# First norm of an AdaLN block: scale by token rows, DMA transposes of fp16 halves, shift as a bias after the projections

## The diff under test

Rows `(x - mean) * (scale * (1 + ca))` are formed by VectorE with a row of 512 factors that a DMA has broadcast to all partitions. ScalarE multiplies them by the token's rstd into the high half, and VectorE forms the low half, both still in token rows (`h_rows`). One DMA transpose issued from SyncE's queue turns both halves, 1 MB, into `h1t`. The shift `sa` leaves `h`: its product with the three weights is computed once, by 96 small matmuls, and added as a bias where the projections' results are read. Tiles 0 and 1 keep the old way with a new layout of `h1t`. The load of the next x tile now follows the transpose in the queue, and the first batch's load of the weight blocks 2 and 3 of a tile follows both.

```diff
# the queue of SyncE, per tile
-                    if prep != "none" and not (last and t >= TPB - 2):
-                        sp.wait_ge(t1_ready, KC * (n + 2))
+                    if prep == "max" and t == 0:
+                        sp.wait_ge(t1_ready, KC * 2)
+                        sp.dma_start(xa, x_tiles[2]).then_inc(xa_in, 16)
+                        rows_out_and_in()
+                    elif prep != "none" and not (last and t == TPB - 1):
+                        sp.wait_ge(h1_done, KC * (n + 2))
+                        sp.sem_inc(passed, 1)
+                        sp.wait_ge(r_ready, KC * n)
+                        sp.sem_inc(passed, 1)
+                        sp.dma_start_transpose(h1t[(t + 1) % 2].rearrange("p l i (k t) -> p (l i k) t", t=P),
+                                               h_rows.rearrange("p l i d -> p (l i d)")).then_inc(h1_in, 16)
+                    if prep != "none" and not (last and t >= TPB - 2) and not (prep == "max" and t == 0):
                         sp.dma_start(xa, x_tiles[n + 2]).then_inc(xa_in, 16)
+                    if prep != "none" and not last and t == 2:
+                        sp.wait_ge(ln_done, TC * (n + 2))
+                        sp.sem_inc(passed, 1)
+                        load_rows(b + 1)
# ScalarE
+            def high_rows(n):
+                act.wait_ge(h1_done, KC * n)
+                if not (isinstance(n, int) and n == 2):
+                    act.wait_ge(h1_in, 16 * (n - 2))
+                act.wait_ge(ln_rstd, n + 1)
+                for i in range(TC):
+                    act.wait_ge(ln_done, TC * n + i + 1)
+                    act.sem_inc(passed, 1)
+                    copy(h_rows[:, 0, i, :], xa[:, i, :], rstd[:, i:i + 1]).then_inc(h1_read, 1)
...
-                        if c == 1 and not (last and t == TPB - 1):
-                            modulate1(n + 1, h1t[(t + 1) % 2], 0, b + (t + 1) // TPB)
+                        if c == 1 and prep == "max" and t == 0:
+                            modulate1(1, h1t[1], 0, 0)
+                        elif c == 1 and not (last and t == TPB - 1):
+                            high_rows(n + 1)
...
+                            nc.scalar.activation(kv_buf[:, c % 2, :], ps[bank_rkv(c, 0)][:, :], ACT.Identity,
+                                                 scale=un_v[:, KC * t + c:KC * t + c + 1],
+                                                 bias=shift_v[:, KC * t + c, bass.ds(b, 1)]).then_inc(v_read, 1)
# VectorE
+            def modulate_rows(tile, b):
+                dve.wait_ge(rows_in, 16 * (b + 1))
+                dve.sem_inc(passed, 1)
+                for i in range(TC):
+                    nc.vector.scalar_tensor_tensor(out=tile[:, i, :], in0=tile[:, i, :], scalar=mv[:, 2 * i:2 * i + 1],
+                                                   in1=a_row, op0=ALU.subtract, op1=ALU.mult).then_inc(ln_done, 1)
+            def low_rows(n):
+                for i in range(TC):
+                    dve.wait_ge(h1_read, KC * n + i + 1)
+                    dve.sem_inc(passed, 1)
+                    nc.vector.scalar_tensor_tensor(out=h_rows[:, 1, i, :], in0=xa[:, i, :], scalar=rstd[:, i:i + 1],
+                                                   in1=h_rows[:, 0, i, :], op0=ALU.mult, op1=ALU.subtract
+                                                   ).then_inc(h1_done, 1)
+            def shifts():
+                dve.wait_ge(shift_ready, 1)
+                done(nc.vector.tensor_copy(shift_tmp.rearrange("p i l b -> p (i l b)"), ps[0][:, 256:256 + 6 * KC * NB]))
+                done(nc.vector.tensor_tensor(shift_out, shift_tmp[:, :, 0, :], shift_tmp[:, :, 1, :], ALU.add))
+                done(nc.vector.tensor_scalar(shift_out[:, 2 * KC:, :], shift_out[:, 2 * KC:, :], un_qkv, None, ALU.mult))
+                for i in range(TPB * KC):
+                    nc.vector.tensor_scalar(shift_v[:, i, :], shift_out[:, i % KC, :], col(un_v, i), None, ALU.mult
+                                            ).then_inc(shift_done, 1)
...
-                            dve.wait_ge(ln_rstd, n + 3)
-                            normalise(xa, xa, ln_done)
+                            modulate_rows(xa, b + (t + 2) // TPB)
# TensorE
+            def shift_products():
+                pe.wait_ge(shift_split, 1)
+                for i in range(3 * KC):
+                    dst = ps[0][:, 256 + 2 * NB * i:256 + 2 * NB * (i + 1)]
+                    o, c = divmod(i, KC)
+                    for k in range(KC):
+                        w = w_rkv[:, KC * o + k, P * c:P * (c + 1)]
+                        w_lo = w_rkv[:, KC * o + k, D + P * c:D + P * (c + 1)]
+                        nc.tensor.matmul(dst.rearrange("p (l b) -> p l b", l=2), w, shift_cols[:, k], start=(k == 0), stop=False)
+                        last = nc.tensor.matmul(dst[:, 0:NB], w_lo, shift_cols[:, k, 0, :], start=False, stop=(k == KC - 1))
+                last.then_inc(shift_ready, 1)
...
-                        pe.wait_ge(h1_done, KC * (n + 1))
+                        if prep == "max" and t < 2:
+                            pe.wait_ge(h1_done, KC * (n + 1))
+                        else:
+                            pe.wait_ge(h1_in, 16 * (n - 1))
...
-                            if c == 1 and not (final and t == TPB - 1):
-                                pe.wait_ge(ln_done, TC * (n + 2))
...
+                            if c == 1 and prep == "max" and t == 0:
+                                pe.wait_ge(ln_done, TC * 2)
+                                pe.wait_ge(h1_read, KC)
                                 for i in range(KC):
-                                    if wo and t == 0 and i == KC - 1:
-                                        pe.wait_ge(gn_stat, 4 * b)
                                     transposes(i, xa, i).then_inc(t1_ready, 1)
...
                         if prep == "max" and t == 0:
                             pe.wait_ge(h1_read, KC * 2)
                             mod_rows_of((CB, GB))
+                            shift_products()
```

More of the change, by code:

```diff
@@ L86, in adaln_block_kernel @@
         w_rkv = place(0, [P, 3 * KC, 2 * D], F16)
-        h1t = [place(24 + 8 * i, [P, KC, 2 * T], F16) for i in range(2)]
+        h1t = [place(24 + 8 * i, [P, 2, TC, KC * P], F16) for i in range(2)]
         xa = place(40, [P, TC, D])
@@ L93, in adaln_block_kernel @@
         h_tmp = place(76, [P, KC, T])
+        h_rows = place(76, [P, 2, TC, D], F16)
+        a_row = place(174, [P, D])
         stage_a = place(86, [P, 2048])
@@ L124, in adaln_block_kernel @@
         mod_rows = place(192, [P, 6 * D])
-        row_tmp = place(174, [P, 4, D])
+        row_tmp = place(150, [P, 4, D])
         watt_stage = [xr[0], xr[1], stage_a.rearrange("p (a b) -> p a b", a=KC),
@@ L132, in adaln_block_kernel @@
         had_half = place(84.5, [P, P], F16)
+        shift_cols = place(84.75, [P, KC, 2, NB], F16)
+        shift_tmp = place(84.8125, [P, 3 * KC, 2, NB])
+        shift_out = place(85.1875, [P, 3 * KC, NB])
+        shift_v = place(85.375, [P, TPB * KC, NB])
         used = [0]
@@ L223, in row_blocks, with by_chunk, token_blocks @@
             return tile.rearrange("p (q two d) -> p two q d", two=2, d=P)[:, h]
+        def by_chunk(tile, half, k):
+            return tile[:, half, :, P * k:P * (k + 1)]
+        def token_blocks(tile):
+            return tile.rearrange("p (i t) -> p i t", t=P)
+        rows_dram = nc.dram_tensor("rows_scratch", [NB, D], F32).ap()
         gates_dram = nc.dram_tensor("gates_scratch", [1, NB * D], F32).ap()
@@ L273, in adaln_block_kernel @@
         h1_done = sem("h1_done")
+        h1_in = sem("h1_in")
+        rows_done = sem("rows_done")
+        rows_out = sem("rows_out")
+        rows_in = sem("rows_in")
+        shift_split = sem("shift_split")
+        shift_ready = sem("shift_ready")
+        shift_done = sem("shift_done")
         v_ready = sem("v_ready")
@@ L393, in gates, with load_rows, rows_out_and_in @@
                              ).then_inc(gate_a_in, 16)
+            def load_rows(b):
+                sp.dma_start(a_row, rows_dram.rearrange("(one b) d -> b one d", one=1)[b].to_broadcast([P, D])
+                             ).then_inc(rows_in, 16)
+            def rows_out_and_in():
+                sp.wait_ge(rows_done, 1)
+                sp.dma_start(rows_dram, mod_rows[0:NB, CA * D:(CA + 1) * D]).then_inc(rows_out, 16)
+                sp.wait_ge(rows_out, 16)
+                load_rows(0)
             def load_block(i):
@@ L425, in phase1 @@
                         sp.dma_start(stage_a.rearrange("p (a b) -> p a b", a=HC), w2_cols[t]).then_inc(prep2_in, 16)
-                    if prep != "none" and not (last and t >= TPB - 2):
-                        sp.wait_ge(t1_ready, KC * (n + 2))
+                    if prep == "max" and t == 0:
[10 more added lines that the diff above has]
+                    if prep != "none" and not (last and t >= TPB - 2) and not (prep == "max" and t == 0):
```

(88 more changed lines are left out.)

## The computation

```python
mod = (silu(c) @ wmod).reshape(4, 6, 1, -1)       # sa, ca, ga, sb, cb, gb per batch
h = layernorm(x) * (1 + ca) + sa
r = sigmoid(h @ Wr.T); k = h @ Wk.T; v = h @ Wv.T
state = cumsum(k * v / clip(scale, 1e-10), time) * scale
x = x + ga * (groupnorm(r * state) * gn_weight + gn_bias) @ Wo.T
h2 = layernorm(x) * (1 + cb) + sb
x = x + gb * fwht(silu(h2 @ W1.T) * (h2 @ W3.T)) @ W2.T
```

## Where the time went without the edit

| | |
|---|---|
| median of 3 runs | 2548.59 us (2546.97 to 2549.1) |
| profiled execution, its own time | 2547.54 us |
| its span | 2545.7 us |
| TensorE matmul busy | 2517.3 us (99%) |
| VectorE busy | 1807.1 us (71%) |
| ScalarE busy | 1119.2 us (44%) |
| GpSimd busy | 961.1 us (38%) |
| chain that ended last | PE 90% of the span |

### One profiled run, no edit

The page is one execution under the profiler, slowest core; times in us unless marked ns, Lnnn a source line. Parts: engine busy times, 40 slices in busy tenths (PEclk is TensorE's granted clock), DMA queues, the critical chain, the costliest instruction groups (busy, mean ns, idle before and its releaser), DMA issues.

```text
span 2545.7 us, 37405 instructions
## 1 busy us (share of the span) xinstructions
PE 2517.3 (99%) x14480; PEld 1425.6 (56%) x14480; DVE 1807.1 (71%) x2232; ACT 1119.2 (44%) x1618; POOL 961.1 (38%) x692
## 2 busy tenths in 40 slices
PE   7999999999999999999999999999999999999999
PEld 2444444444444746557475665747566574756656
DVE  8988878877776676767567675856767685676655
ACT  3235545445464354435435443443544444353433
POOL 0113435335555334226233423523342352344323
PEclk9999999999999999999999999999999999999999
DMA  7333342535447325323522532352253235324322
GB/s 276 124 133 112 112 174 95 190 128 171 152 163 283 103 102 200 112 89 111 190 101 102 200 112 92 108 200 97 103 193 116 88 108 203 102 102 155 119 84 73
DMA packets 104549, 348.68 MB, mean 137 GB/s; under 512 B 7348, under 2 KB 23092, under 8 KB 96824
## 3 DMA queue, kind: packets, MB, share of 16 engines
q1 hardware_dynamic: 104376, 346.29, 38.6%
HBM read 286.47 MB, written 59.79 MB: 136 GB/s over the span
## 4 chain that ended last, share of the span: by engine, by line
PE 90%; POOL 2%; DMA 1%; issue 1%; ACT 0%; DVE 0%; POOLq 0%; SPq 0%; ACTq 0%; DVEq 0%
PE bank L1773 15%; PE bank L1775 15%; PE bank L1777 15%; PE bank L1852 8%; PE bank L1851 8%; PE bank L1849 8%; PE bank L1566 5%; PE bank L1568 5%; PE bank L1567 5%; PE bank L1574 2%; PE bank L1732 1%; PE bank L1734 1%; PE bank L1733 1%; POOL arena L691 1%; PE bank L1612 1%
## 5 line engine op out<-in xcount | busy, mean ns | idle before, releaser
L1773 PE MATMUL bank<-arena 128*128 128x512 f16 x1792 | 679.2, 379 | 0.1
L1775 PE MATMUL bank<-arena 128*128 128x512 f16 x1792 | 679.2, 379 | 0.0
L1777 PE MATMUL bank<-arena 128*128 128x512 f16 x1792 | 679.2, 379 | 0.0
L751 ACT ACTIVATE arena<-bank 128x512 f32<-128x512 f32 (+1 forms) x502 | 297.2, 597 | 863.4 <-PE bank L1777 697.7
L1852 PE MATMUL bank<-arena 128*128 128x256 f16 x1792 | 488.5, 273 | 0.0
L1849 PE MATMUL bank<-arena 128*128 128x256 f16 x1792 | 488.5, 273 | 0.0
L1851 PE MATMUL bank<-arena 128*128 128x256 f16 x1792 | 488.4, 273 | 0.0
L751 ACT ACTIVATE arena<-arena 128x512 f16<-128x512 f32 (+4 forms) x392 | 356.5, 950 | 118.3 <-DVE arena L1509 39.6
L717 POOL TENSOR_TENSOR arena<-arena 128x512 f32<-128x512 f32 x64 | 95.2, 1487 | 607.8 <-DVE arena L1469 409.1
L1566 PE MATMUL bank<-arena 128*128 128x512 f16 x768 | 291.8, 380 | 5.0 <-DVE arena L1086 4.9
L1777 PEld LDWEIGHTS bank<-arena 128*128 128x128 f16 x1792 | 175.4, 98 | 211.3
(11 more groups left out here) (155 smaller groups left out, 3630.5 us busy)
## 6 DMA issues: line engine op xcount, KB each, us to landing
arena<-w_scratch SPq DMA_DIRECT2D x128, 896.0 KB, 4.6
arena<-w_scratch SPq DMA_DIRECT2D x112, 512.0 KB, 3.4
arena<-x SPq DMA_DIRECT2D x32, 1024.0 KB, 5.7
arena<-x_scratch SPq DMA_DIRECT2D x30, 1024.0 KB, 7.5
x_scratch<-arena SPq DMA_DIRECT2D x16, 1024.0 KB, 3.9
w_scratch<-arena SPq DMA_DIRECT2D x8, 1792.0 KB, 8.7
arena<-w SPq DMA_DIRECT2D x8, 1024.0 KB, 6.6
arena<-w2t SPq DMA_DIRECT2D x8, 1024.0 KB, 8.0
```

The costliest lines, as they stand in the source:

```text
L751: return nc.scalar.activation(dst, src, ACT.Copy, scale=scale)
L1773: nc.tensor.matmul(psum[:, :], buf[:, kk, 2 * w, :], hop[:, h, 2 * kk, :], start=(first and kk == 0), stop=False, skip_group_check=True)
L1775: nc.tensor.matmul(psum[:, :], buf[:, kk, 2 * w, :], hop[:, h, 2 * kk + 1, :], start=False, stop=False, skip_group_check=True)
L1777: end = nc.tensor.matmul(psum[:, :], buf[:, kk, 2 * w + 1, :], hop[:, h, 2 * kk, :], start=False, stop=(last and kk == 1), skip_group_chec ...
```

## Timing with the edit

Slower: a run takes 1.3% more time than it did.

The changed kernel takes 2580.72 us (median of 4 runs, 2577.94 to 2581.58) against 2548.35 us before (also four runs, one more than the table above has): 32.4 us more, ratio 1.0126, 95% interval 1.0108 to 1.0143. The profiled execution has a span of 2578.9 us, 33.2 more than before.

A forecast was written before the change was run, and what follows sets the result against it. The prediction took TensorE to bound the stage that the change touches. It summed -24.4 (transposes) + 9.4 (shift products) + 7 (stalls) = -8 us, so 2540 us, range 2520 to 2585.

The forecast's parts named there:

- slower at 0.34: The prediction's chance that the changed kernel is slower, beside faster 0.53 and within 0.2% 0.13.
- The fourteen tiles lose 1.74 us each: Attention stage: fourteen of sixteen tiles lose their sixteen fp32 TensorE transposes, 14 x 1.74 = 24.4 us off the bounding engine.
- The 96 small products for the shifts: Added on TensorE once, each with a weight load of 98 ns; up to 9.4 us if loads set their pitch.
- At 10 us for the transpose the later tiles hold: Between low halves' end and next tile's first product: 19.4 us for the 1 MB transpose, 9 us in the first batch.
- 6 to 8 us of stalls in tiles 1 to 4: Allowance for the next x load and first-batch weight blocks queuing behind the transpose; entered in the sum as 7 us.
- VectorE's 15% of spare time: In tiles 1 to 4, VectorE's spare share, set beside the stalls; it was 84.55 us busy from 100 to 200 us.
- The strongest way to slower: Transpose takes some 25 us; eleven tiles wait about 6 us, three about 16, 114 in all: near 2648 us.

## Afterwards

### Why the prediction was wrong

The change made the kernel slower by 32.4 us (2580.72 against 2548.35), where 8 us faster had been forecast, with slower at 0.34; the time lies inside the range of 2520 to 2585, near its upper end and 40 us above the forecast of 2540, so that it lies inside is no merit of the sum.

The main cause is the order of SyncE's queue. Each DMA transpose was put ahead of the next x load and, in the first batch, ahead of weight blocks whose peaks VectorE takes in a fixed order between its other work. It is issued only when VectorE has finished the low halves, it holds the queue for about 5 us, in two tiles for 8, and the loads behind it land late. VectorE waited 47 us for x and weight blocks, TensorE 32 us for VectorE. With only these loads issued ahead of the transpose the same kernel took 2543.5 us, 36.4 us less (each kernel compared with the kernel before that ran beside it): more than the whole loss. The weight blocks of the first batch alone gave 20.4 us, x in the later batches alone 16.6.

The steps of the forecast, one by one:

- *The fourteen tiles lose 1.74 us each, 24.4 us in all.* Right: a tile without a wait went from 43.18 to 41.44 us.
- *The 96 small products for the shifts cost up to 9.4 us, at the pace of weight loads of 98 ns.* Too much: the first starts at 77.70 and the next tile's first product at 80.14, so they cost 2.44 us, 25 ns each; eight products at the low clock followed right behind them, which cost 1.7 us more. The length of a weight load's record is not the pace at which such loads follow each other.
- *At 10 us for the transpose the later tiles hold, with 19.4 us of room.* The transpose landed in 6.8 us (median). The room was smaller than forecast, as the low halves were ready later: in the undisturbed tile the transpose was issued at 450.10 and the next tile's first product came at 464.44, 14.3 us later. It was still ample, and TensorE waited for the transpose only in the first batch, 3.5 us in all. The later tiles did not hold for another reason, which the forecast had put at nothing there: in tiles 4 to 11 VectorE waited up to 4.2 us for the x behind it, came late to the output projection's results, and TensorE stood 4.9 us in tile 8 and 4.5 in tile 12. In tiles 6 to 12 its waits came to 16.8 us, 2.3 before.
- *6 to 8 us of stalls in tiles 1 to 4, and none behind them.* This is the step that failed. TensorE's waits in tiles 1 to 4 came to 23.0 us, 0.1 before. The mechanism was named, the loads that queue behind the transpose, but it was set beside VectorE's 15% of spare time over the stretch. VectorE's order is fixed, and a block that is 10 us late stops everything behind it; spare time elsewhere in the tile did not catch it. Tiles 2 and 3 alone lost 24 us. In the whole stage TensorE's waits rose from 22 to 62 us.
- *The clock was left out.* Behind the new waits of 6.2, 5.7, 4.7, 4.3, 4.0 and 3.9 us the products ran at half pace (0.43 us instead of 0.22) for some us; 47 more of them than before cost 10 us, and eight fp32 products 2.7 us. With the loads moved ahead the slow products went from 58 to 30.
- *The strongest way to slower, a transpose of 25 us, with TensorE waiting for it.* The direction came true, not the mechanism: with the loads ahead, leaving the transposes out altogether gained only 2.7 us.

The sum as the traces have it: -24.4 of transposes, +2.4 of shift products, +40 of waits, +2.1 because each of the 13 additional waits costs 0.16 us more than its bracket shows, +10 of products and +2.7 of fp32 products at the low clock make +33; the spans differ by 33.2.

That the later point of the weight loads (behind the low halves instead of behind TensorE's transposes) costs something by itself is seen where the transposes were left out and the order kept: 2552.1 us, with 13 us of waits in the first batch, where VectorE still waited 4.9 and 6.4 us for weight blocks. With the transposes out, moving the loads ahead was still worth 11.3 us (2541.2 us); the other 25 us of the 36.4 are the transpose in front of the loads. The transfer itself is not the main cause: with the loads ahead, leaving it out gained only 2.7 us. Why the kernel with both kinds of loads ahead gains only 4 us and not some 20 is told by its trace, not by a run of its own: waits of 5.1 us for a w2 load and 4.3 us for VectorE in tile 3, each with a low clock or other waits about it.

### What to carry to other kernels

When work moves from a bounding engine to a DMA queue, price the transfer's place in the queue, not only its length: list the loads issued behind it, and behind whatever the queue must wait for before it, and look up, for each, which engine needs it next in its fixed order. An engine's average spare time says nothing on such a wait. Issue the loads that an engine needs soon ahead of the long transfer, and count a wait of the matmul engine of some us at more than its length: here 40 us of added waits brought some 11 us of low clock with them.

### What the runs showed of the hardware

A DMA transpose of 1 MB of fp16 from SBUF to SBUF lands 6.8 us after its issue (median of fourteen, 6.7 to 10.4), where a plain x load of 1 MB lands after 5.6 us. The Trainium skill, page "Advanced Engine Details and Errata", section "X-Bar Transpose (TRN2)", says that such transposes are as fast as plain transfers; this trace nearly agrees, 6.8 against 5.6 us, a fifth more; the load compared with starts outside SBUF.

What was not expected is that issuing it holds SyncE's queue: 4.7 to 5.6 us in twelve of fourteen tiles (5.03 us at 109.05, though nothing else had been issued for 30 us), and over 8 us in two, some us after a w2 load or weight loads were issued, while the x load behind it is issued in 0.4 to 0.6 us. Here are one of the long ones and the x load behind it, in the timeline of the changed kernel:

```profile
576.16 8.29 SPq L469 DMA_TRANSPOSE arena<-arena  x1
584.51 0.57 SPq L472 DMA_DIRECT2D arena<-x  x1
```

With an x load issued directly ahead of it, as where both kinds of loads were moved, the transpose held the queue for 6.6 to 7.8 us and once for 11.0, and landed after 9.0 us (median). A plain load can be held as well: in the kernel before, the x load behind a w2 load took 5.07 us to issue.

```profile
538.05 0.68 SPq L425 DMA_DIRECT2D arena<-w2t  x1
542.58 5.07 SPq L429 DMA_DIRECT2D arena<-x  x1
```

The granted clock also fell once with no wait before it: the first products of tile 1, at 80.14 us, came every 0.43 us right behind the 96 small products of 4 and 8 columns, which ran back to back, and the mean granted clock from 80.14 to 83.40 us was 0.50. That it followed from the small products is not shown: in the kernel with both kinds of loads ahead and the transposes left out, the same products stood there and tile 1 began at the usual pace.
